# Macaron block on eight cores: where the residual is centred, and which engine copies the score stacks

## What was changed

- The four centring matmuls on `xt` (`centred_inputs`) and ScalarE's copy of their result into `xc` are removed. GpSimd subtracts the mean from `x` in token form, into `xn`, after its part of the queries; `residual_turned` multiplies `xn` by the identity in four matmuls of 128 columns in place of two of 256 columns on `xc`.
- VectorE keeps one stack copy (upper half of the first keys). ScalarE makes the upper half of the second keys and the copy of query stack (0, 1) besides those that it had.
- Query stack (0, 1) is turned into bank 3, and the projection of the second queries and the values is in bank 5.
- The turns of the second query stacks come after pairs 1 and 2 instead of 0 and 1, their copies after exponentials 3 and 5 instead of 1 and 3. The copies of the values move from ahead of the first exponential to behind the second.

```diff
--- before.py
+++ after.py
@@ -57,16 +57,15 @@
 
 
 
-ON_DVE = (0, 1)
-ON_ACT = [(0, 0), (1, 0), (1, 1)]
+STACKS = [(0, 0), (0, 1), (1, 0), (1, 1)]
 
 
 SUM_BANK = (0, 1)
 TURN_BANK, H_BANK, Y_BANK, SSQ_BANK = (2, 3), (4, 5, 6, 7), (2, 4), 3
 ROWS_BANK = 0
 WC_BANK = (5, 6)
-XT_BANK, KP_BANK, QP_BANK, RP_BANK, XC_BANK = (0, 1), (2, 4), (6, 7), (3, 3), 5
-KT_BANK, QT_BANK = (0, 2), (1, 6, 5, 5)
+XT_BANK, KP_BANK, QP_BANK, RP_BANK = (0, 1), (2, 4), (6, 7), (5, 5)
+KT_BANK, QT_BANK = (0, 2), (1, 3, 5, 5)
 MAX_BANK, ST_BANK, O_BANK, X_BANK = (4, 0, 7), (6, 1, 3, 2), 5, 3
 XN_BANK = (0, 1)
 NMAX, NST = len(MAX_BANK), len(ST_BANK)
@@ -128,7 +127,6 @@
 
 
         xt = sb("xt", [P, KD, S])
-        xc = sb("xc", [P, KD, S])
         qk = sb("qk", [P, ROWS[2][1], HD])
         by_cos = sb("by_cos", [P, ROWS[2][1], ROT])
         by_sin = sb("by_sin", [P, ROWS[2][1], ROT])
@@ -165,10 +163,10 @@
         FFN_SEMS = ("xh_done xl_done h_done relu_done u_done uh_act uh_dve ul_done y_done ssq_done sq_dve sq_act rows_done "
                     "rows_out rows_turned ms_done gain_done x_done").split()
         ffn_sem = [{n: sem(f"f{i}_{n}") for n in FFN_SEMS} for i in range(2)]
-        ATT_SEMS = ("wcp_done wc_done xt_done kp_done qp_done rp_done xcp_done xc_done ks_done qs_done rs_done va_done "
+        ATT_SEMS = ("wcp_done wc_done xt_done kp_done qp_done rp_done xc_done ks_done qs_done rs_done va_done "
                     "kmul_done krot_done khi_done klo_done qmul_done qrot_done qhi_done qlo_done rmul_done rrot_done "
                     "rhi_done rlo_done kt_done qt_done kst_done kst_dve qst_done "
-                    "qst_dve s_done max_done st_done exp_done pv_done osb_done oturn_done rden_done ao_done aturn_done "
+                    "s_done max_done st_done exp_done pv_done osb_done oturn_done rden_done ao_done aturn_done "
                     "at_done wom_done woc_done xn_done wo_done x_done").split()
         a = {n: sem(f"a_{n}") for n in ATT_SEMS}
         stored = sem("stored")
@@ -375,14 +373,6 @@
             project(QP_BANK, QCOL, P, "qp_done")
             project(RP_BANK, RCOL, P + HKV * HD, "rp_done")
 
-            def centred_inputs():
-
-                for k_out in range(KD):
-                    for k in range(KD):
-                        mm = e.matmul(ps[:, XC_BANK, S * k_out:S * k_out + S], centring[:, int(k != k_out), :], xt[:, k, :],
-                                      start=k == 0, stop=k == KD - 1, skip_group_check=True)
-                mm.then_inc(a["xcp_done"], 1)
-
             def stack_keys(c):
 
                 e.wait_ge(a["klo_done"], 1)
@@ -398,7 +388,7 @@
                 else:
                     e.wait_ge(a["rlo_done"], 1)
                     if c == 0:
-                        e.wait_ge(a["xc_done"], 1)
+                        e.wait_ge(a["va_done"], NT)
                     else:
                         queries_stacked(1, 0)
                 for i in range(2):
@@ -409,10 +399,7 @@
                 mm.then_inc(a["qt_done"], 1)
 
             def queries_stacked(n, c):
-                if (n, c) == ON_DVE:
-                    e.wait_ge(a["qst_dve"], 1)
-                else:
-                    e.wait_ge(a["qst_done"], ON_ACT.index((n, c)) + 1)
+                e.wait_ge(a["qst_done"], STACKS.index((n, c)) + 1)
 
             def maxima_scores(m):
 
@@ -426,8 +413,7 @@
                     e.wait_ge(a["kst_done"], 1)
                     e.wait_ge(a["kst_dve"], 1)
                 if hp == 2 and t == 0:
-                    e.wait_ge(a["kst_done"], 2)
-                    e.wait_ge(a["kst_dve"], 2)
+                    e.wait_ge(a["kst_done"], 3)
                 if m >= NMAX:
                     e.wait_ge(a["max_done"], m - NMAX + 1)
                 e.matmul(ps[:, MAX_BANK[m % NMAX], :], q_st[:, hp, P * t:P * t + P],
@@ -438,12 +424,9 @@
                 j = hp % HKV
                 if hp == 0:
                     e.wait_ge(dve_const, 2 + NT)
-                    e.wait_ge(a["qst_dve"], 1)
                 if hp == 1:
-                    e.wait_ge(a["va_done"], NT)
                     queries_stacked(0, 1)
-                    e.wait_ge(a["kst_done"], 2)
-                    e.wait_ge(a["kst_dve"], 2)
+                    e.wait_ge(a["kst_done"], 3)
                 if 2 * hp + 1 >= NST:
                     e.wait_ge(a["exp_done"], 2 * hp + 2 - NST)
                 for i in range(2):
@@ -467,7 +450,7 @@
                 e.wait_ge(a["exp_done"], HKV * (v + 1))
                 if v == 0:
                     e.wait_ge(a["va_done"], NT)
-                    e.wait_ge(a["qst_done"], len(ON_ACT))
+                    e.wait_ge(a["qst_done"], len(STACKS))
                 else:
                     e.wait_ge(a["ao_done"], v)
                 if v == 2:
@@ -497,8 +480,11 @@
                 for k in range(KD):
                     if k == 1:
                         e.wait_ge(a["exp_done"], HQ - 2)
-                    e.matmul(ps[:, XN_BANK[k], 0:S], ident[:], xc[:, k, :], start=True, stop=False,
-                             skip_group_check=True)
+                    if k == 0:
+                        e.wait_ge(a["xc_done"], NT)
+                    for t in range(NT):
+                        e.matmul(ps[:, XN_BANK[k], P * t:P * t + P], xn[:, t, P * k:P * k + P], ident[:],
+                                 start=t == 0, stop=False, skip_group_check=True)
 
             def project_turned(gp, k):
                 e.wait_ge(a["at_done"], gp + 1)
@@ -522,7 +508,6 @@
                 if gp == 1:
                     mm.then_inc(a["wo_done"], 1)
 
-            centred_inputs()
             stack_keys(0)
             stack_queries(0, 0)
             stack_keys(1)
@@ -543,8 +528,8 @@
                             turn_values(v)
                     if w == 12:
                         turn_heads(0)
-                if hp < 2:
-                    stack_queries(1, hp)
+                if hp in (1, 2):
+                    stack_queries(1, hp - 1)
             turn_values(2)
             residual_turned()
             values(3)
@@ -639,11 +624,12 @@
                 e.wait_ge(a[rotated], 1)
                 e.activation(part_of(group, 0), copies_of(group), ACT.Copy).then_inc(a[done], 1)
 
-            def stacked_keys(c):
+            def stacked_keys(c, i):
                 e.wait_ge(a["kt_done"], c + 1)
                 if c == 0:
                     e.wait_ge(k_zeros, 2)
-                e.activation(k_st[0:STACK, 2 * c:2 * c + 2, 0, :], halves(ps[0:STACK, KT_BANK[c], :]),
+                p0 = STACK * i
+                e.activation(k_st[p0:p0 + STACK, 2 * c:2 * c + 2, i, :], halves(ps[p0:p0 + STACK, KT_BANK[c], :]),
                              ACT.Copy).then_inc(a["kst_done"], 1)
 
             def stacked_queries(n, c):
@@ -671,21 +657,26 @@
             high_parts(KEYS, "krot_done", "khi_done")
             high_parts(FIRST, "qrot_done", "qhi_done")
             scaled(RP_BANK, P + HKV * HD, SECOND, "rp_done", "rs_done")
-            stacked_keys(0)
-            stacked_queries(*ON_ACT[0])
-            stacked_keys(1)
-            e.wait_ge(va_ones, 1)
-            for t in range(NT):
-                c0 = (P + HKV * HD) * t + P
-                e.activation(va[:, t, :, 0:HD], ps[:, RP_BANK[t], c0:c0 + HKV * HD].rearrange("p (j d) -> p j d", j=HKV),
-                             ACT.Copy, scale=rstd[:, t:t + 1]).then_inc(a["va_done"], 1)
+            def values_in():
+
+                e.wait_ge(va_ones, 1)
+                for t in range(NT):
+                    c0 = (P + HKV * HD) * t + P
+                    e.activation(va[:, t, :, 0:HD], ps[:, RP_BANK[t], c0:c0 + HKV * HD].rearrange("p (j d) -> p j d", j=HKV),
+                                 ACT.Copy, scale=rstd[:, t:t + 1]).then_inc(a["va_done"], 1)
+
+            stacked_keys(0, 0)
+            stacked_queries(0, 0)
+            stacked_keys(1, 0)
+            stacked_keys(1, 1)
+            stacked_queries(0, 1)
             high_parts(SECOND, "rrot_done", "rhi_done")
-            e.wait_ge(a["xcp_done"], 1)
-            e.activation(xc[:], halves(ps[:, XC_BANK, :]), ACT.Copy).then_inc(a["xc_done"], 1)
             for w in range(HQ):
                 exponentials(w)
-                if w in (1, 3):
-                    stacked_queries(*ON_ACT[1 + w // 2])
+                if w == 1:
+                    values_in()
+                if w in (3, 5):
+                    stacked_queries(1, w // 2 - 1)
                 for v in range(NQUART - 1):
                     if w == min(HKV * v + 6, HQ - 3):
                         if v == 2:
@@ -874,17 +865,10 @@
                 e.tensor_tensor(part_of(group, 1), copies_of(group), part_of(group, 0).bitcast(F32),
                                 ALU.subtract).then_inc(a[done], 1)
 
-            def stacked_keys(c):
-                e.wait_ge(a["kt_done"], c + 1)
-                if c == 0:
-                    e.wait_ge(k_zeros, 2)
```

(17 more changed lines are left out.)

## The computation

```python
x = x + 0.5 * ffn(layernorm(x), W_fc, W_proj)     # 256 -> 1024 -> 256, ternary weights in groups of 64,
x = x + attention(layernorm(x), Wq, Wk, Wv, Wo)   #   squared relu, rms norm in the middle
x = x + 0.5 * ffn(layernorm(x), W_fc, W_proj)

def attention(x):                                 # 256 tokens, 16 query heads, 4 key heads, head size 16
    q, k, v = x @ Wq, x @ Wk, x @ Wv
    q, k = rope(q), rope(k)                       # rotates the first 8 of 16 elements
    p = softmax(q @ k.T / 4)
    return (p @ v) @ Wo
```

## The kernel as it stood

| | before |
|---|---|
| time, median of 3 executions | 78.01 us (77.44 to 78.69) |
| the profiled execution: its time, its span | 78.26 us, 76.5 us |
| spans of the eight cores | 74.4 to 76.5 us |
| granted TensorE clock, mean of each core | 0.986 to 1.000 |
| busy, core of the profile: PE, PEld | 66.9 us (88%), 51.4 us (67%) |
| busy: DVE, ACT, POOL | 50.0 us (65%), 45.3 us (59%), 17.5 us (23%) |

### Profiler output for the unedited kernel

The page is one execution under the profiler, slowest core; times in us unless marked ns, Lnnn a source line. Parts: engine busy times, 40 slices in busy tenths (PEclk is TensorE's granted clock), DMA queues, the critical chain, the costliest instruction groups (busy, mean ns, idle before and its releaser), DMA issues.

```text
span 76.5 us, 1308 instructions; the slowest of 8 cores (74.4 to 76.5 us)
## 1 busy us (share of the span) xinstructions
PE 66.9 (88%) x473; PEld 51.4 (67%) x473; DVE 50.0 (65%) x126; ACT 45.3 (59%) x94; POOL 17.5 (23%) x25
## 2 busy tenths in 40 slices
PE   2910999999999999999899999999999999999720
PEld 0200355898769975999579959687557689987610
DVE  4912999999999959295997756835022125998240
ACT  3203999999999204585948865757521529891400
POOL 5800046566626730307150000000000000000030
PEclk9999999999999999999999999999999999999999
DMA  0799998100000000000000000000000000000004
GB/s 1 226 164 277 234 349 281 54 0 0 4 9 0 0 0 0 0 0 4 0 0 0 9 0 0 0 0 0 0 9 0 0 0 0 0 0 9 0 0 137
DMA packets 2022, 3.38 MB, mean 44 GB/s; under 512 B 352, under 2 KB 608, under 8 KB 2016
## 3 DMA queue, kind: packets, MB, share of 16 engines
q1 hardware_dynamic: 1872, 3.03, 14.0%
q10 hardware_dynamic: 144, 0.26, 1.2%
HBM read 3.03 MB, written 0.26 MB: 43 GB/s over the span
## 4 chain that ended last, share of the span: by engine, by line
issue 50%; ACT 13%; DVE 13%; DMA 8%; PE 8%; POOL 3%; POOLq 1%; DVEq 1%
DMA wfc<-w_fc 8%; PE ps L370 4%; ACT prob L582 4%; ACT prob L583 4%; DVE prob L748 4%; DVE w_signed L756 3%; DVE ul L775 3%; PE ps L382 2%; POOL q_parts L992 2%; ACT k_st L646 1%; DVE x L806 1%; POOLq L76 1%; POOL gain L957 1%; DVE on_diag L795 1%; DVE prob L755 1%
## 5 line engine op out<-in xcount | busy, mean ns | idle before, releaser
L952 POOL TENSOR_TENSOR w<-prob,w_signed 128x512 fp32r<-128x512 bf16 x8 | 9.9, 1238 | 12.9 <-DVE w_signed L756 12.9
L657 ACT ACTIVATE prob<-ps 128x512 f32<-128x512 f32 x16 | 8.9, 596 | 4.0 <-PE ps L460 4.0
L893 DVE TENSOR_REDUCE nmax<-ps 128x2 fp32r<-128x512 f32 x16 | 10.1, 683 | 1.1 <-PE ps L433 1.0
L957 POOL TENSOR_TENSOR gain<-ms,neg_half 128x2 f32<-128x2 f32 x2 | 1.4, 706 | 34.4 <-DVE ms L790 33.2
L279 PE MATMUL ps<-w,uh 128*128 128x256 f32 x32 | 8.6, 305 | 0.0
L226 PE MATMUL ps<-filler 128*128 128x512 bf16 x17 | 7.1, 545 | 1.4 <-DVE filler L809 1.4
L267 PE MATMUL ps<-xh,w 128*128 128x256 f32 x32 | 7.9, 324 | 0.0
L279 PE MATMUL ps<-w,ul 128*128 128x256 f32 x32 | 7.7, 278 | 0.0
L775 DVE TENSOR_TENSOR ul<-u,uh 128x512 fp32r<-128x512 f32 x8 | 7.0, 887 | 0.4
L235 PE MATMUL ps<-prob,group_ones 128*128 128x512 bf16 x8 | 4.0, 506 | 3.6 <-ACT prob L582 3.6
L460 PE MATMUL ps<-ident_r,nmax 128*128 128x256 f32 x32 | 6.7, 292 | 0.1
(11 more groups left out here) (113 smaller groups left out, 138.6 us busy)
## 6 DMA issues: line engine op xcount, KB each, us to landing
wfc<-w_fc SPq DMA_DIRECT2D x4, 256.0 KB, 6.7
wproj<-w_proj SPq DMA_DIRECT2D x4, 256.0 KB, 8.7
wqkv<-w_qkv SPq DMA_DIRECT2D x1, 384.0 KB, 9.4
x<-hidden ACTq DMA_DIRECT2D x1, 256.0 KB, 6.5
wo<-w_o SPq DMA_DIRECT2D x1, 256.0 KB, 8.7
y<-x SPq DMA_DIRECT2D x2, 128.0 KB, 1.8
rope_sb<-rope SPq DMA_DIRECT2D x1, 16.0 KB, 8.8
```

What stands on the lines that cost most here:

```text
L657: e.activation(prob[:, :, w, :], halves(ps[:, ST_BANK[w % NST], :]), ACT.Exp, scale=HD ** -0.5).then_inc(a["exp_done"], 1)
L893: e.tensor_reduce(nmax[:, hp, t, :], halves(ps[:, MAX_BANK[m % NMAX], :]), AX.X, ALU.max, negate=True).then_inc(a["max_done"], 1)
L952: e.tensor_tensor(chunk_out(c), halves(w_mark[:, c, :]), halves(w_signed[:, c, :]), ALU.mult).then_inc(tern_done, 1)
```

## Timing with the edit

New time over old: 0.9861, so faster.

| | before | after |
|---|---|---|
| time, median of 15 executions each | 78.18 us (77.44 to 78.71) | 77.07 us (76.51 to 77.96) |
| ratio after to before, 95% interval | | 0.9861 (0.9819 to 0.9904) |
| the profiled execution: its time, its span | 78.26 us, 76.5 us | 76.61 us, 74.8 us |
| spans of the eight cores | 74.4 to 76.5 us | 73.2 to 74.8 us |
| granted TensorE clock, mean of each core | 0.986 to 1.000 | 0.985 to 0.998 |

What follows compares the result with a forecast made beforehand. The chain from last projection to first exponential was taken to set the start of a loop in which TensorE is always busy; 0.9 us won there gave 78.0 - 0.9 = 77.1 us, range 76.3 to 78.0.

Steps and rivals of the forecast that it cites:

- The centring matmuls hold up the turns: Ahead of the key turns: without these matmuls, filling TensorE from 33.11 to 35.00, the first query copy starts 0.45 us earlier.
- VectorE's query copy delays the maxima: Before the first maxima: without VectorE's own copy, 37.08 to 37.77, they begin near 36.7, 1.0 us earlier.
- ScalarE is through with its added copies just before the first exponential: ScalarE before the attention: three stack copies and one high part end near 38.4, just ahead of the exponential at 38.55.
- The rest should only shift: After the first exponential: turns, scores and subtractions stay the same in number, so about 0.9 us won is kept.
- The strongest way to the slow side: In the attention loop: late second query stacks and GpSimd's slowing of maxima undo the gain, 78.6 us; no separate chance given.
- the two late copies: Second query stacks on ScalarE hold up score tile eight and the first values product, 0.6 us twice.
- GpSimd's share: Part of the slow case: GpSimd's work slows VectorE's maxima by its share; no size of its own.

## Afterwards

### Why the prediction held, and what it missed

The change made the kernel faster by 1.4% (ratio 0.9861, 0.9819 to 0.9904), from 78.18 to 77.07 us; 77.1 us had been forecast. The main cause: the first exponential of the attention, and with it a loop in which TensorE has hardly a gap, starts 0.92 us earlier, and 0.78 us of that reaches the end. Two delays ahead of it went: TensorE turns keys and queries 0.43 us earlier without the centring matmuls, and VectorE starts the maxima another 0.51 us earlier without its two later stack copies. Times below count from ScalarE's copies of the second queries, the last work ahead of the change that all kernels share; the end is VectorE's last work. One trace was read for each kernel; up to the first values product its eight cores stand within 0.03 us of the slowest, which the table shows, at the end within 0.06.

| kernel | first maximum | first exponential | first values product | end |
|---|---|---|---|---|
| before | +3.71 | +5.58 | +10.57 | +39.39 |
| after | +2.77 | +4.66 | +9.73 | +38.61 |
| after, centring matmuls put back | +3.19 | +5.07 | +10.15 | +39.00 |
| after, VectorE's two copies put back | +3.33 | +5.20 | +10.27 | +39.18 |
| before, only the residual changed | +3.34 | +5.21 | +10.21 | +39.05 |
| after, second query stacks a pair of heads earlier again, as before | +2.77 | +4.69 | +10.60 | +39.44 |
| after, query stack (0, 1) back in the bank of the first transposed scores | +2.77 | +5.25 | +10.32 | +39.23 |

The gain at the end, 0.78 us, is somewhat under the timed 1.1 us and inside its interval (0.75 to 1.41). That the time came out at 77.07 for a forecast of 77.1 is in part luck: a gain of 0.9 us had been forecast from the 78.01 us of three executions, while the kernel before took 78.18 us over fifteen and the timed gain was 1.1.

- *The centring matmuls hold up the turns; without them the first query copy starts 0.45 us earlier.* Right: 0.43 us (+2.00 to +1.57). With the four matmuls alone put back, 1.9 us of TensorE work, the first exponential came 0.41 us and the end 0.39 us later, and the kernel was at 0.9954 (0.9916 to 0.9991) of the one before. The change of the residual alone, made in the kernel before, gave 0.34 us at the end of the trace (ratio 0.9962, 0.9923 to 1.0002).
- *VectorE's query copy delays the maxima; without it they begin 1.0 us earlier in all.* Right: 0.94 us (+3.71 to +2.77). With both of its copies back on VectorE the first maximum was 0.56 and the first exponential 0.54 us later (ratio to before 0.9955, 0.9917 to 0.9993), although ScalarE then stood idle for 2.05 us.
- *ScalarE is through with its added copies just before the first exponential.* Right and close: its last work ahead of the exponential ends at +4.40, the exponential starts at +4.66 and waits for TensorE's subtraction.
- *The rest should only shift; turns, scores and subtractions stay the same in number.* This is the step that failed as an argument, though its number held. Not everything shifts: the low part of the second queries, which GpSimd makes once ScalarE has made the high part, ends at +5.78 after the change, 0.45 us later than before (+5.33). The reason is the copies given to ScalarE, which stand ahead of the high part: it starts at +3.78 instead of +3.35, and with VectorE's copies back on VectorE the low part ended at +4.52. With the second stacks turned one pair of heads earlier, in their former order, TensorE, through with the first pair at +5.09, waited 0.73 us for the low part, and the kernel took what it took before (1.0000, 0.9968 to 1.0033), its first exponential as early as with the change. Turning them one pair later puts other work in that place; the turn then starts at +6.34, 0.56 us behind its input. The forecast had named the later order only as a risk. Beside copies moved to ScalarE it is needed for the whole gain. It is not needed for all of the parts: with only the residual changed, the former order let 0.34 us through, and no turn waited for the low part, there at +4.92. Whether ScalarE's high part, put ahead of the added copies, would have done instead of the later order was not tried.
- *The bank* was in no term of the sum. It was needed as well: with query stack (0, 1) turned into the bank of the first transposed scores, these waited 0.82 us for the copy, and 0.59 us of the 0.92 at the first exponential was gone (ratio to before 0.9976, 0.9931 to 1.0022). VectorE and the bank are two conditions of the same subtraction; it starts when the later one is met.
- *The strongest way to the slow side: late second stacks and GpSimd's new work slow the loop, 78.6 us.* It did not come. The forecast priced the two late copies at 1.2 us, which from 77.1 gives 78.3; the other 0.3, GpSimd's share, had no price of its own. The first values product came 0.84 us earlier, not later. GpSimd's subtraction took 1.84 us while VectorE made maxima; the three that lie beside it took 685 ns on average, all sixteen 684 (683 before). The four narrower residual matmuls took 1.06 us for 1.03.

The losses from putting back one part, 0.39, 0.57, 0.83 and 0.62 us at the end of the trace for the matmuls, VectorE's copies, the order and the bank, add up to 2.4 us, three times the gain. VectorE's copies, the order and the bank are thus conditions and not shares: with any one of them missing, most or all of the gain is gone. The centring matmuls are closer to a share, as taking them out gave 0.34 us alone and 0.39 us beside the rest. Less TensorE work as such is not the cause, as 1.9 us of it back cost 0.4 us by the trace. By the ratios each loss is 0.2 to 0.3 us larger (0.7, 0.7, 1.1 and 0.9 us, give or take 0.4 to 0.5), which their intervals do not part from the trace's; the sizes here are the trace's.

The Trainium skill, "Perfetto Trace Analysis", under "Identifying Performance Opportunities", says that one generally improves a kernel by improving its most contended engine. TensorE, busiest both in matmuls (88% of the span) and in weight loads (67%), is that engine here. The runs narrow the advice: TensorE's work counted only by what stood behind it, 0.4 us for 1.9 us of matmuls, and giving two copies back to VectorE, at 65%, cost more, 0.57 us.

What is open: the 0.08 us that are lost between the first exponential and the first values product. The kernels with the later second stacks and the later copies of the values take 5.07 to 5.08 us there, the kernel before and the one with only the residual changed 4.99 to 5.00, so they go with that order; which row causes them is not shown. Open too is whether ScalarE's copy of the centred residual would by itself have cost something if only that had stayed; that was not tried.

### What to carry to other kernels

Where a loop without gaps follows a chain of short steps, find the step that starts the loop, list every input it waits for with the time that each is ready, and move all that are late; moving one gains only down to the next. After each move ask which input further on did not get earlier (here GpSimd's, at +5.78, later even, as work was put ahead of what it needs), and put other ready work ahead of its use. Put work that is wanted late, such as a residual, on an engine that idles, and not in front of a critical turn on a busy one.

### What the runs showed of the hardware

- GpSimd's 128x256 subtraction of a per-row value took 936 ns on average beside VectorE's maxima, and these, which read PSUM, were not slowed: the three beside it took 685 ns, all sixteen 684 ns, and 683 ns in the kernel without it. The Trainium skill, "SBUF — State Buffer", section "SBUF: two separate sides", says that GpSimd shares a port pair as an exclusive lock with those VectorE operations that use a two-port mode or read two SBUF inputs; the maxima are neither, and the trace agrees.
- TensorE's gap of 0.78 us ahead of the key turns did not lower its clock: the granted clock was 1.00, that is 2.4 GHz, in the stretches from 29 to 56 us in the traces before and after.
- The Trainium skill, "Perfetto Trace Analysis", section "Matmul Optimizations", advises to use all eight PSUM banks so that more can run at once. Both kernels use all eight; beyond the advice, the run with the query stack back in the bank of the first transposed scores shows that it counts which stages share one: 0.82 us of waiting, 0.59 us at the first exponential.
